# Key products and turned rows from one stream of matmuls, in a two-block image kernel

## The chip, the cores and the metric

The kernel runs on one core of a Trainium2 chip. A core has five engines with instruction streams of their own: TensorE (PE; the profile lists its weight loads apart, as PEld), VectorE (DVE), ScalarE (ACT), GpSimd (POOL) and SyncE (SP, which here only issues transfers). They share SBUF, and TensorE writes its products into PSUM, eight banks of 128 partitions x 512 float32 values. The metric is the device time of one execution in microseconds (us); lower is better.

## The reference

x is a batch of 8 images, each 256 channels x 128 x 128 pixels, float32. Two blocks follow each other:

```python
x = x + involution(gn(x), ...)         # per-pixel 3x3 weights from a small conv
x = x + linear_attention(gn(x), ...)

def linear_attention(x, Wq, bq, Wk, bk, Wv, bv):      # 8 heads of 32 channels
    q = softplus(proj(Wq, bq)); k = softplus(proj(Wk, bk)); v = proj(Wv, bv)
    kv = einsum('bpmn,bpcn->bpmc', k, v)              # sum over all pixels n
    norm = 1.0 / einsum('bpnc,bpc->bpn', q, sum(k) + EPS)
    return einsum('bpnm,bpmc,bpn->bpcn', q, kv, norm)
```

softplus(z) is computed in this kernel as max(z, 0) + ln(1 + exp(-|z|)). The change is in the part that makes k and sums its products with the normalised image over all pixels.

## The kernel before

The 8 images go through one after the other. For each there are three passes over the image X, which stays in SBUF: the involution (block 1), the **key pass** and the query pass (block 2). Each engine has its own hand-written program with the same loops, and semaphores tie them together; there is no scheduler, so the order on an engine is the order of the code. Below, u counts the 64 steps (`PAIRS`) of the key pass of one image; a step treats two image rows, 256 pixels, all 256 channels. Buffers and banks are double, with `par` = u % 2.

One step u of the key pass is, engine by engine:

- DVE `split_x`: normalises two rows of X into `xs` (two instructions, L833), casts them to a float16 high part (L836) and subtracts to get a float16 low part (L838). High and low part together are `x_parts`. SP stores `x_parts` to memory for the query pass.
- PE `k_of`: pixels x channels keys. For each 128-pixel half t and each channel half h three float16 matmuls accumulate high x high, high x low and low x high of image and key weights (`wk_parts`), 12 of 256 columns in all (L1120), into one bank, `KZ_BANK + par`, then signal `kz_mm`. After that four float32 transposes of `xs` against the unit matrix `ident` (L1128) write the normalised rows turned to pixels x channels into the bank `KT_BANK + par`, and signal `kt_mm`.
- DVE `k_bias`: scales the keys and adds the bias, from PSUM into `k_sb` (L846), and signals `kz_biased`.
- ACT `k_pair`: Abs, Exp and Ln over `k_act` (L514, L516, L518, in `softplus_log`, each behind a drain) and `kl_ready`; then a copy of the turned rows from PSUM into `xt_sb` (L565) and `kt_evac`.
- DVE `k_sum`: max(k, 0) plus the Ln result (L853), and `k_ready`.
- PE `kx_add`: keys times turned rows, summed over all steps in two banks (L1138). These are four float32 matmuls of 257 columns, which the trace records as eight.

The programs of the engines interleave the steps. PE runs k_of(u+1), kx_add(u), k_of(u+2), kx_add(u+1) and so on. DVE runs split_x(u+2), k_sum(u), k_bias(u+1), split_x(u+3), k_sum(u+1), k_bias(u+2). ACT runs k_pair(u), k_pair(u+1). POOL does nothing in this pass.

`act.drain()` and `dve.drain()` make an engine finish what it has issued before the next instruction starts. `x1_sums` holds sums that ACT gathers in block 1, and `stats` holds those that DVE gathers in the query pass for the next image. `wk_parts` is made once, before the first image.

Of the kernel before, what the change touches and what calls it, by code (L numbers as in the profile page):

```python
# [59 lines left out]
def two_block_kernel(nc, x, w1t, b1, wd, bd, w2t, b2, wk, bk, wq_in, wv_in, bq, bv, inside_in, turns_in, gmean_in, headmask_in, out,  # L60
# [4 lines left out]
    with ExitStack() as ctx:  # L65
# [13 lines left out]
        w2_s = sb("w2_s", [P, KW, 2 * NW // KW])  # L79
        wk_parts = sb("wk_parts", [P, 2, HALVES, CH], FP16)  # L80
        w_scale = sb("w_scale", [P, 4])
# [29 lines left out]
        y2 = sb("y2", [P, 2, 2, PADW])  # L111
        x1_sums = sb("x1_sums", [P, 2, HALVES, NB])
        x1_tot = sb("x1_tot", [P, 2, HALVES])
# [61 lines left out]
        Y_BANK, Y2_BANK = 2, 3  # L175
        KZ_BANK, KT_BANK, KX_BANK = 0, 2, 4
        QZ_BANK, NUM_BANK, OUT_BANK = 0, 2, 6
# [43 lines left out]
        kz_mm = sem("kz_mm")  # L221
        kt_mm = sem("kt_mm")
        kz_biased = sem("kz_biased")
# [218 lines left out]
        def _(act):  # L442
# [68 lines left out]

            def softplus_log(dst, z, scale=1.0):

                nc.scalar.activation(dst, z, ACT.Abs, scale=scale)  # L514
                act.drain()
                nc.scalar.activation(dst, dst, ACT.Exp, scale=-1.0)  # L516
                act.drain()
                return nc.scalar.activation(dst, dst, ACT.Ln, bias=1.0)  # L518

            nc.scalar.preload_act_table_set("natural_log_exp_and_others")  # L520
# [32 lines left out]
            def attention(i, last):  # L553
# [3 lines left out]
                def k_pair(u, par):  # L557
                    act.wait_ge(kz_biased, PAIRS * i + u + 1)
                    if not first(u, 2):
                        act.wait_ge(k_ready, PAIRS * i + u - 1)  # L560
                    softplus_log(k_act[:, par, :], k_sb[:, par, :, :].rearrange("p t m -> p (t m)")).then_inc(kl_ready, 1)
                    act.wait_ge(kt_mm, PAIRS * i + u + 1)
                    if not first(u, 2):
                        act.wait_ge(kx_done, PAIRS * i + u - 1)
                    nc.scalar.copy(xt_sb[:, par, :, 0:CH], ps[:, KT_BANK + par, :].rearrange("p (t m) -> p t m", t=2)  # L565
                                   ).then_inc(kt_evac, 1)

                k_pair(0, 0)
# [44 lines left out]
        def _(dve):  # L613
# [84 lines left out]
            for half in range(2):  # L698
                lane = slice(half * CR, (half + 1) * CR)
                for e in range(2):  # L700
                    for o in range(2):
# [3 lines left out]
                        for kw in range(KW):  # L705
# [3 lines left out]


            nc.vector.tensor_reduce(w_max[:, 0:1], wk_raw.rearrange("p h m -> p (h m)"), mybir.AxisListType.X, ALU.max,
                                    apply_absolute_value=True)
# [17 lines left out]
            dve.drain()  # L730
            nc.vector.tensor_copy(wk_parts[:, 0, :, :], wk_raw)
            nc.vector.tensor_copy(wq_parts[:, 0, :, :], wq_raw)
            dve.drain()
            nc.vector.tensor_tensor(wk_parts[:, 1, :, :], wk_raw, wk_parts[:, 0, :, :], ALU.subtract)
            nc.vector.tensor_tensor(wq_parts[:, 1, :, :], wq_raw, wq_parts[:, 0, :, :], ALU.subtract).then_inc(wq_made, 1)
# [77 lines left out]
            def attention(i, last):  # L813
# [13 lines left out]
                def split_x(u, par, half=None):  # L827

                    if not first(u, 2):
                        dve.wait_ge(kt_mm, PAIRS * i + u - 1)  # L830
                        dve.wait_ge(parts_stored[par], 16 * (NB * i + half))
# [9 lines left out]
                def k_bias(u, par):  # L841

                    dve.wait_ge(kz_mm, PAIRS * i + u + 1)
                    if not first(u, 2):
                        dve.wait_ge(kx_done, PAIRS * i + u - 1)
                    nc.vector.scalar_tensor_tensor(k_sb[:, par, :, :], ps[:, KZ_BANK + par, :].rearrange("p (t m) -> p t m", t=2), w_scale[:, 2:3],  # L846
                                                   bk_all[:, :].unsqueeze(1).to_broadcast([P, 2, CH]), ALU.mult, ALU.add).then_inc(kz_biased, 1)
# [114 lines left out]
        def _(pe):  # L962
# [144 lines left out]
            def attention(i, last):  # L1107
# [3 lines left out]
                def k_of(u, par):  # L1111

                    pe.wait_ge(xs_ready, PAIRS * i + u + 1)
                    if not first(u, 2):
                        pe.wait_ge(kz_biased, PAIRS * i + u - 1)
                    for t in range(2):
                        z = ps[:, KZ_BANK + par, t * CH:(t + 1) * CH]
                        for h in range(HALVES):
                            for xp, wp in ((0, 0), (0, 1), (1, 0)):
                                ins = mm(z, x_parts[:, par, xp, h, t * P:(t + 1) * P], wk_parts[:, wp, h, :],  # L1120
                                         start=(h == 0 and xp == 0 and wp == 0), stop=(h == 1 and xp == 1))
                    ins.then_inc(kz_mm, 1)
                    if not first(u, 2):
                        pe.wait_ge(kt_evac, PAIRS * i + u - 1)
                    for t in range(2):
                        for h in range(HALVES):
                            o = t * CH + h * P
                            ins = mm(ps[:, KT_BANK + par, o:o + P], xs[:, par, h, t * P:(t + 1) * P], ident,  # L1128
                                     start=True, stop=True, is_transpose=True)
                    ins.then_inc(kt_mm, 1)  # L1130

# [159 lines left out]
```

## Time and profile before

| | us |
|---|---|
| median of three runs (6511.63 to 6512.39) | 6511.64 |
| the profiled execution | 6513.59 |
| its span, first to last instruction | 6511.8 |
| PE busy | 6197.0 (95%) |
| PEld busy (weight loads) | 5178.5 (80%) |
| DVE busy | 5480.5 (84%) |
| ACT busy | 4614.3 (71%) |
| POOL busy | 3440.3 (53%) |

The profiled execution is 1.95 us above the median of the runs. The mean granted TensorE clock is 0.989 of full speed. Durations of matmuls in the profile are pipelined ones: each lasts longer than the distance to the next, so a sum of durations is no measure of what a group takes. The chain of work gives the distances.

### The profile page before, as it was taken

The page shows a single profiled execution, that of the slowest core. Times are in us where ns is not written, and L with a number is a line of the kernel's source. Part 1 is how long each engine was busy: PE and PEld are TensorE (multiplying, and loading weights), DVE is VectorE, ACT ScalarE, POOL GpSimd, SP SyncE. Part 2 cuts the span into 40 slices and gives each one's busy share as a digit, 9 for nine tenths or more (in the row PEclk, how much of TensorE's full clock was granted, in tenths as well). Part 3 has the DMA queues.
Part 4 walks back from the last instruction along what each step waited for, and adds up shares of the span by engine and source line. Part 5 has one row for each costly group of instructions (what it writes and reads, how often), then busy time and mean ns, then how long its engine had stood idle before and what let it go on. Part 6 is the DMA issues. An engine that isn't in the chain of part 4 may idle for free.

```text
span 6511.8 us, 150170 instructions
## 1 busy us (share of the span) xinstructions
PE 6197.0 (95%) x43796; PEld 5178.5 (80%) x43796; DVE 5480.5 (84%) x8147; ACT 4614.3 (71%) x8705; POOL 3440.3 (53%) x3076
## 2 busy tenths in 40 slices
PE   4999999999999999999999999999999999999999
PEld 3888778887788877888778887788877888788786
DVE  7998779987899868998689986898878988789875
ACT  3766877668776686766867669676696766967668
POOL 3980269703696036960379504794047940489304
PEclk9999999999999999999999999999999999999999
DMA  3002640026300272002720128101280012800125
GB/s 113 0 13 73 208 133 0 17 74 219 116 0 22 74 235 96 0 27 74 251 75 0 33 80 260 54 0 38 77 279 33 0 43 89 279 17 0 47 85 181
DMA packets 494898, 555.62 MB, mean 85 GB/s; under 512 B 26005, under 2 KB 291609, under 8 KB 494745
## 3 DMA queue, kind: packets, MB, share of 16 engines
q1 hardware_dynamic: 489032, 542.72, 26.6%
q10 hardware_dynamic: 5712, 11.01, 0.5%
q8 instruction: 77, 1.26, 0.1%
q14 instruction: 77, 0.62, 0.0%
HBM read 273.93 MB, written 268.70 MB: 83 GB/s over the span
## 4 chain that ended last, share of the span: by engine, by line
PE 67%; POOL 13%; issue 11%; DVE 4%; ACT 1%; DMA 1%; POOLq 1%; DVEq 1%; ACTq 0%; SPq 0%
PE ps L1138 14%; PE ps L1120 10%; PE ps L1160 9%; POOL place L403 9%; PE ps L1197 7%; PE ps L1048 7%; PE ps L1023 5%; PE ps L1208 3%; PE ps L1128 3%; POOL arena L396 3%; PE ps L1040 3%; PE ps L1002 2%; DVE arena L775 2%; PE ps L1011 2%; DMA X<-x_in 1%
## 5 line engine op out<-in xcount | busy, mean ns | idle before, releaser
L775 DVE TENSOR_TENSOR arena<-ps,arena 128x512 f32<-128x512 f32 (+2 forms) x2176 | 2367.1, 1150 | 1.4 <-issue 1.4
L428 POOL TENSOR_TENSOR arena<-arena 128x512 f32<-128x512 f32 x512 | 641.1, 1273 | 2709.3 <-ACT arena L592 2709.3
L403 POOL TENSOR_TENSOR place<-arena 128x768 f32<-128x768 f32 x1024 | 1870.1, 1826 | 34.9 <-DVE arena L775 31.0
L1138 PE MATMUL ps<-arena 128*128 128x257 f32 x4096 | 1011.2, 389 | 16.1 <-DVE arena L853 16.1
L1048 PE MATMUL ps<-turns,place 128*128 128x128 f32 x6144 | 856.0, 276 | 80.1 <-POOL place L408 40.7
L1138 PEld LDWEIGHTS ps<-arena 128*128 128x128 f32 x4096 | 737.0, 190 | 127.5 <-DVE arena L853 21.9
L1048 PEld LDWEIGHTS ps<-turns,place 128*128 128x128 f32 x6144 | 688.7, 141 | 145.9 <-POOL place L403 95.1
L396 POOL TENSOR_TENSOR arena<-w_last,arena 128x256 f32<-128x256 f32 x1024 | 637.5, 623 | 257.3 <-DVE w_last L767 257.3
L1120 PE MATMUL ps<-wk_parts,arena 128*128 128x256 f16 x6144 | 755.8, 273 | 3.6 <-DVE arena L838 3.6
L514 ACT ACTIVATE arena<-arena 128x512 f32<-128x512 f32 x512 | 323.1, 631 | 580.3 <-DVE arena L846 580.3
L1048 PE MATMUL ps<-turns,arena 128*128 128x128 f32 x5120 | 727.3, 273 | 2.7 <-DVE arena L775 2.7
L1120 PEld LDWEIGHTS ps<-wk_parts,arena 128*128 128x128 f16 x6144 | 599.0, 98 | 145.4 <-DVE arena L838 13.0
L1023 PE MATMUL ps<-y,wdiag 128*128 128x256 f32 x3072 | 708.8, 380 | 3.6 <-ACT y L465 3.6
L1048 PEld LDWEIGHTS ps<-turns,arena 128*128 128x128 f32 x5120 | 599.2, 143 | 30.7 <-issue 4.4
L1023 PEld LDWEIGHTS ps<-y,wdiag 128*128 128x128 f32 x3072 | 562.4, 190 | 76.6 <-ACT y L465 7.4
L1160 PE MATMUL ps<-arena,place 128*128 128x512 f16 x2560 | 619.8, 381 | 0.0
L1197 PE MATMUL ps<-arena 128*128 128x132 f32 x4096 | 522.3, 282 | 16.8 <-POOL arena L428 15.0
L495 ACT COPY arena<-ps 128x512 f32<-128x512 f32 x512 | 298.1, 584 | 318.6 <-PE ps L1011 301.9
L1197 PEld LDWEIGHTS ps<-arena 128*128 128x128 f32 x4096 | 485.4, 192 | 48.2 <-POOL arena L428 47.1
L917 DVE TENSOR_TENSOR X<-ps,X 128x1024 f32 (+1 forms) x256 | 313.4, 1224 | 203.2 <-PE ps L1208 203.2
L853 DVE SCALAR_TENSOR_TENSOR arena<-arena 128x512 f32<-128x512 f32 x512 | 354.5, 692 | 137.2 <-ACT arena L518 127.9
L506 ACT ACTIVATE unread<-X,gn_neg 128x512 bf16 (+1 forms) x512 | 370.0, 723 | 120.6 <-DVE X L751 46.0
(124 smaller groups left out, 10488.5 us busy)
## 6 DMA issues: line engine op xcount, KB each, us to landing
x_store<-arena SPq DMA_DIRECT2D x512, 256.0 KB, 2.3
out_dram<-X SPq DMA_DIRECT2D x256, 512.0 KB, 3.3
X<-x_in SPq DMA_DIRECT2D x235, 512.0 KB, 4.4
arena<-x_store SPq DMA_DIRECT2D x384, 256.0 KB, 3.1
place<-x_store SPq DMA_DIRECT2D x128, 256.0 KB, 3.7
arena<-x_in ACTq DMA_DIRECT2D x21, 512.0 KB, 4.9
X<-arena SPq DMA_DIRECT2D x21, 512.0 KB, 3.6
place<-wv_in SPq DMA_DIRECT2D x8, 256.0 KB, 2.8
```

What stands on the lines that cost most here:

```text
L396: nc.gpsimd.tensor_tensor(prod[:, r, TAPS - 1, :].rearrange("p (g c) -> p g c", c=GC), w_last[:, r // 2, r % 2, :].unsqueeze(2).to_broadca ...
L403: ins = nc.gpsimd.tensor_tensor(sums[:, r % 2, :, :], prod[:, r, 0:KW, :], prod[:, r, KW:2 * KW, :], ALU.add)
L428: nc.gpsimd.tensor_tensor(q_sb[:, par, h, :], q_sb[:, par, h, :], q_act[:, par, h, :], ALU.add).then_inc(q_ready, 1)
L506: ins = nc.scalar.activation(unread[:, :], xa, ACT.Square, bias=gn_neg[:, h:h + 1], accum_out=x1_sums[:, 1, h, bass.ds(b, 1)])
L775: return nc.vector.tensor_tensor(prod[:, r, lo:lo + n, :].rearrange("p (r k) (g c) -> p r k g c", r=rows, c=GC), ps[:, W_BANK + r // 2, w: ...
L853: nc.vector.scalar_tensor_tensor(k, k, 0.0, k_act[:, par, :], ALU.max, ALU.add).then_inc(k_ready, 1)
L1023: ins = mm(ps[:, Y2_BANK, 0:2 * COLS].rearrange("p (r c) -> p r c", r=2), wdiag[:, e, kw, :], y[:, par, e:e + 2, kw:kw + COLS], start=(e = ...
L1048: return mm(ps[:, INV_BANK + r // 2, o:o + P], source, turns[:, k % KW, :], start=start, stop=stop, is_transpose=True)
L1120: ins = mm(z, x_parts[:, par, xp, h, t * P:(t + 1) * P], wk_parts[:, wp, h, :], start=(h == 0 and xp == 0 and wp == 0), stop=(h == 1 and x ...
L1138: ins = mm(ps[:, KX_BANK + h, 0:XO], k_sb[:, par, t, h * P:(h + 1) * P], xt_sb[:, par, t, :], start=(first(u, 1) and t == 0), stop=(isinst ...
L1160: ins = mm(z, wq_parts[:, wp, ih, h * P:(h + 1) * P], q_parts[par][xp][:, ih, :], start=(xp == 0 and wp == 0 and ih == 0), stop=(xp == 1 a ...
L1197: ins = mm(ps[:, NUM_BANK + c, h * NUM_COLS:(h + 1) * NUM_COLS], q_sb[:, par, h, c * P:(c + 1) * P], kv_w[:, h, :], start=True, stop=True)
```

## The change

The four transposes of a step are gone. The float16 high part of the key weights is now laid out as `wk_high`, three blocks side by side in one row of 640 columns: the weights of channel half 1 (256 columns), the unit matrix (128), and the weights of channel half 0 (256). A matmul whose moving side is 384 columns of it writes keys and turned rows at once. Each 128-pixel half t has a bank of its own, with the turned rows of channel half 0 in columns 0 to 127, the keys in 128 to 383, and the turned rows of half 1 in 384 to 511. High part and low part of the image both run over the unit matrix, and so their sum, the turned row, is built up in PSUM. The low part of the weights, `wk_low`, is 256 columns wide as before.

`k_of` now waits for `kz_biased` and `kt_evac` of step u-2 before its first matmul, and signals `kz_mm` once, behind its last. `kt_mm` is gone: `split_x` waits for `kz_mm` in its place. On ACT the copy of the turned rows stands between Abs and Exp. `x1_sums` now lies in the memory of `stats`.

```diff
-        wk_parts = sb("wk_parts", [P, 2, HALVES, CH], FP16)
+        wk_high = sb("wk_high", [P, 2 * CH + P], FP16)
+        wk_low = sb("wk_low", [P, HALVES, CH], FP16)
...
-        x1_sums = sb("x1_sums", [P, 2, HALVES, NB])
+        x1_sums = stats[:, :, :, :].rearrange("p h t s -> p (h t s)")[:, 0:2 * HALVES * NB].rearrange("p (s h t) -> p s h t", s=2, h=HALVES)
...
-        KZ_BANK, KT_BANK, KX_BANK = 0, 2, 4
+        KZ_BANK, KX_BANK = 0, 4
...
-            def softplus_log(dst, z, scale=1.0):
-
-                nc.scalar.activation(dst, z, ACT.Abs, scale=scale)
-                act.drain()
-                nc.scalar.activation(dst, dst, ACT.Exp, scale=-1.0)
-                act.drain()
-                return nc.scalar.activation(dst, dst, ACT.Ln, bias=1.0)
-
...
                     act.wait_ge(kz_biased, PAIRS * i + u + 1)
                     if not first(u, 2):
                         act.wait_ge(k_ready, PAIRS * i + u - 1)
-                    softplus_log(k_act[:, par, :], k_sb[:, par, :, :].rearrange("p t m -> p (t m)")).then_inc(kl_ready, 1)
-                    act.wait_ge(kt_mm, PAIRS * i + u + 1)
+                    nc.scalar.activation(k_act[:, par, :], k_sb[:, par, :, :].rearrange("p t m -> p (t m)"), ACT.Abs)
                     if not first(u, 2):
                         act.wait_ge(kx_done, PAIRS * i + u - 1)
-                    nc.scalar.copy(xt_sb[:, par, :, 0:CH], ps[:, KT_BANK + par, :].rearrange("p (t m) -> p t m", t=2)
+                    nc.scalar.copy(xt_sb[:, par, :, 0:CH].rearrange("p t (h n) -> p t h n", h=HALVES),
+                                   ps[:, KZ_BANK + 2 * par:KZ_BANK + 2 * par + 2, :].rearrange("p t (b n) -> p t b n", n=P)[:, :, 0:4:3, :]
                                    ).then_inc(kt_evac, 1)
+                    act.drain()
+                    nc.scalar.activation(k_act[:, par, :], k_act[:, par, :], ACT.Exp, scale=-1.0)
+                    act.drain()
+                    nc.scalar.activation(k_act[:, par, :], k_act[:, par, :], ACT.Ln, bias=1.0).then_inc(kl_ready, 1)
...
-            nc.vector.tensor_copy(wk_parts[:, 0, :, :], wk_raw)
+            for h in range(HALVES):
+                nc.vector.tensor_copy(wk_place(h), wk_raw[:, h, :])
+            nc.vector.tensor_copy(wk_high[:, CH:CH + P], ident)
...
-            nc.vector.tensor_tensor(wk_parts[:, 1, :, :], wk_raw, wk_parts[:, 0, :, :], ALU.subtract)
+            for h in range(HALVES):
+                nc.vector.tensor_tensor(wk_low[:, h, :], wk_raw[:, h, :], wk_place(h), ALU.subtract)
...
                 def split_x(u, par, half=None):
                     if not first(u, 2):
-                        dve.wait_ge(kt_mm, PAIRS * i + u - 1)
+                        dve.wait_ge(kz_mm, PAIRS * i + u - 1)
...
-                    nc.vector.scalar_tensor_tensor(k_sb[:, par, :, :], ps[:, KZ_BANK + par, :].rearrange("p (t m) -> p t m", t=2), w_scale[:, 2:3],
+                    nc.vector.scalar_tensor_tensor(k_sb[:, par, :, :], ps[:, KZ_BANK + 2 * par:KZ_BANK + 2 * par + 2, P:P + CH], w_scale[:, 2:3],
...
                     pe.wait_ge(xs_ready, PAIRS * i + u + 1)
                     if not first(u, 2):
                         pe.wait_ge(kz_biased, PAIRS * i + u - 1)
-                    for t in range(2):
-                        z = ps[:, KZ_BANK + par, t * CH:(t + 1) * CH]
-                        for h in range(HALVES):
-                            for xp, wp in ((0, 0), (0, 1), (1, 0)):
-                                ins = mm(z, x_parts[:, par, xp, h, t * P:(t + 1) * P], wk_parts[:, wp, h, :],
-                                         start=(h == 0 and xp == 0 and wp == 0), stop=(h == 1 and xp == 1))
-                    ins.then_inc(kz_mm, 1)
                     if not first(u, 2):
                         pe.wait_ge(kt_evac, PAIRS * i + u - 1)
                     for t in range(2):
+                        bank = KZ_BANK + 2 * par + t
                         for h in range(HALVES):
-                            o = t * CH + h * P
-                            ins = mm(ps[:, KT_BANK + par, o:o + P], xs[:, par, h, t * P:(t + 1) * P], ident,
-                                     start=True, stop=True, is_transpose=True)
-                    ins.then_inc(kt_mm, 1)
+                            both, wide = ps[:, bank, h * P:h * P + CH + P], wk_high[:, (1 - h) * CH:(1 - h) * CH + CH + P]
+                            high, low = (x_parts[:, par, n, h, t * P:(t + 1) * P] for n in range(2))
+                            if h == 0:
+                                mm(both, high, wide, start=True, stop=False)
+                            else:
+                                mm(ps[:, bank, P + CH:], high, wide[:, CH:], start=False, stop=False)
+                                mm(ps[:, bank, P:P + CH], high, wide[:, 0:CH], start=False, stop=False)
+                            mm(ps[:, bank, P:P + CH], high, wk_low[:, h, :], start=False, stop=False)
+                            ins = mm(both, low, wide, start=False, stop=(h == 1))
+                    ins.then_inc(kz_mm, 1)
```

The order of instructions at two places follows; in these rows "arena" is the memory that holds `xs`, `x_parts`, `k_sb`, `k_act` and `xt_sb`, "ps" is PSUM, and a wait behind a row is one that the instruction is issued with.

ScalarE, one step in the loop of the key pass, before:

```order
L560 REGISTER_ALU [waits kz_biased]
L514 ACTIVATE arena<-arena 128x512 [waits k_ready]
L516 ACTIVATE arena<-arena 128x512
L518 ACTIVATE arena<-arena 128x512
L565 COPY arena<-ps 128x2x256 [waits kx_done,kt_mm]
```

And the same step after:

```order
L552 REGISTER_ALU [waits kz_biased]
L553 ACTIVATE arena<-arena 128x512 [waits k_ready]
L556 COPY arena<-ps 128x2x256 [waits kx_done]
L560 ACTIVATE arena<-arena 128x512
L562 ACTIVATE arena<-arena 128x512
```

The copy moved from behind Ln, the third ACTIVATE, to a place between Abs and Exp, the first and second.

TensorE, one step in the loop of the key pass (k_of, then kx_add of the step before), before:

```order
L1115 REGISTER_ALU [waits xs_ready]
L1120 MATMUL ps<-wk_parts,arena 128x256 [waits kz_biased]
L1120 MATMUL ps<-wk_parts,arena 128x256 x11
L1128 MATMUL ps<-turns,arena 128x128 [waits kt_evac]
L1128 MATMUL ps<-turns,arena 128x128 x3
L1134 ISA
L1138 MATMUL ps<-arena 128x257 [waits kt_evac,k_ready]
L1138 MATMUL ps<-arena 128x257 x3
```

And after, the first 128-pixel half of k_of; the second repeats its seven rows without the waits:

```order
L1118 REGISTER_ALU [waits xs_ready]
L1127 MATMUL ps<-wk_high,arena 128x384 [waits kt_evac,kz_biased]
L1131 MATMUL ps<-wk_low,arena 128x256
L1132 MATMUL ps<-wk_high,arena 128x384
L1129 MATMUL ps<-wk_high,arena 128x128
L1130 MATMUL ps<-wk_high,arena 128x256
L1131 MATMUL ps<-wk_low,arena 128x256
L1132 MATMUL ps<-wk_high,arena 128x384
```

Sixteen matmuls became fourteen, and the wait for `kt_evac` moved from the transposes to the head of the step.

## Rows read from the trace of the kernel before

**Rows 1.** The page: instructions by line, busy us, mean ns, idle time before them.
```profile
L1138 PE MATMUL ps<-arena 128*128 128x257 f32 x4096 | 1011.2, 389 | 16.1 <-DVE arena L853 16.1
L514 ACT ACTIVATE arena<-arena 128x512 f32<-128x512 f32 x512 | 323.1, 631 | 580.3 <-DVE arena L846 580.3
```
**Rows 2.** The chain that ended last, mid key pass: start us, us, what.
```profile
592.99 1.31 PE ps L1120 x12
594.30 0.44 PE ps L1128 x4
594.74 1.85 PE ps L1138 x8
596.58 1.31 PE ps L1120 x12
597.89 0.44 PE ps L1128 x4
598.33 1.78 PE ps L1138 x8
```
**Rows 3.** Timeline, mid key pass: start us, us, engine line [idle before].
```profile
600.95 0.69 DVE L853 SCALAR_TENSOR_TENSOR arena<-arena 128x512 f32<-128x512 f32 x1 [0.26 <-ACT arena L518]
601.56 0.74 DVE L846 SCALAR_TENSOR_TENSOR arena<-ps,w_scale,bk_all 128x512 f32<-128x512 f32 x1
601.70 2.00 PE L1138 MATMUL ps<-arena 128*128 128x257 f32 x8
602.41 0.63 ACT L514 ACTIVATE arena<-arena 128x512 f32<-128x512 f32 x1 [1.02 <-DVE arena L846]
603.11 0.63 ACT L516 ACTIVATE arena<-arena 128x512 f32<-128x512 f32 x1
603.53 1.47 PE L1120 MATMUL ps<-wk_parts,arena 128*128 128x256 f16 x12
603.65 0.69 DVE L838 TENSOR_TENSOR arena<-arena 128x512 f16<-128x512 f32 x1
603.81 0.63 ACT L518 ACTIVATE arena<-arena 128x512 f32<-128x512 f32 x1
604.35 0.57 ACT L565 COPY arena<-ps 128x512 f32<-128x512 f32 x1
604.48 0.69 DVE L853 SCALAR_TENSOR_TENSOR arena<-arena 128x512 f32<-128x512 f32 x1
605.15 0.75 DVE L846 SCALAR_TENSOR_TENSOR arena<-ps,w_scale,bk_all 128x512 f32<-128x512 f32 x1
606.01 0.63 ACT L514 ACTIVATE arena<-arena 128x512 f32<-128x512 f32 x1 [1.08 <-DVE arena L846]
```
**Rows 4.** Timeline, first step of an image's key pass.
```profile
473.63 0.75 DVE L846 SCALAR_TENSOR_TENSOR arena<-ps,w_scale,bk_all 128x512 f32<-128x512 f32 x1
474.42 0.63 ACT L514 ACTIVATE arena<-arena 128x512 f32<-128x512 f32 x1 [5.73 <-DVE arena L846]
476.48 0.69 DVE L853 SCALAR_TENSOR_TENSOR arena<-arena 128x512 f32<-128x512 f32 x1
477.08 0.75 DVE L846 SCALAR_TENSOR_TENSOR arena<-ps,w_scale,bk_all 128x512 f32<-128x512 f32 x1
477.86 0.63 ACT L514 ACTIVATE arena<-arena 128x512 f32<-128x512 f32 x1 [0.94 <-DVE arena L846]
```
**Rows 5.** Line 514 in the first image: count, ns min/median/max, first and last start.
```profile
L514 ACT ACTIVATE arena<-arena x64: 629/630/635, 474.4 to 698.5; 128x512 f32<-128x512 f32 x64
```
**Rows 6.** The chain in the query pass: 512 float16 columns.
```profile
743.33 2.59 PE ps L1160 x12
```
**Rows 7.** Windows: length, PE, PEld, DVE, ACT, POOL busy, PEclk, DMA share, GB/s.
```profile
466.00:471.50 5.50, 4.60 (x8) 2.27 (x8) 3.41 (x17) 0.69 (x4) 0.00 (x0) 0.50 0.26 92
500.00:680.00 180.00, 180.00 (x1220) 155.57 (x1218) 161.63 (x304) 120.04 (x203) 0.00 (x0) 1.00 0.25 73
```
**Rows 8.** Groups of instructions from 500 to 680 us: weight loads and the copy.
```profile
L1138 PEld LDWEIGHTS ps<-arena 128*128 128x128 f32 x402 | 72.2, 189 | 10.5
L1120 PEld LDWEIGHTS ps<-wk_parts,arena 128*128 128x128 f16 x612 | 59.7, 98 | 13.3
L565 ACT COPY arena<-ps 128x512 f32<-128x512 f32 x51 | 29.1, 570 | 0.0
L1128 PEld LDWEIGHTS ps<-turns,arena 128*128 128x128 f32 x204 | 23.9, 141 | 0.6
```
**Rows 9.** The page: one ScalarE read of PSUM with scale and bias from memory.
```profile
L580 ACT ACTIVATE arena<-ps,bq_s,w_scale 128x512 f32<-128x512 f32 x512 | 397.7, 777 | 71.7 <-PE ps L1160 55.6 <-issue 11.6
```

More of the change, by code:

```diff
@@ L221, in two_block_kernel @@
         kz_mm = sem("kz_mm")
-        kt_mm = sem("kt_mm")
         kz_biased = sem("kz_biased")
@@ L708, in _, with wk_place @@
             in_parts(b2_parts, b2_row[:, :], NW, EDGES).then_inc(init_done, 1)
+            def wk_place(h):
+                return wk_high[:, CH + P:] if h == 0 else wk_high[:, 0:CH]
             nc.vector.tensor_reduce(w_max[:, 0:1], wk_raw.rearrange("p h m -> p (h m)"), mybir.AxisListType.X, ALU.max,
```

## The prediction

> **What bounds the kernel now.** The change touches the key pass alone, so I read first how many steps that pass has and how long one takes, and then what sets that length. Line 514, the Abs of a step, runs 512 times in all [rows 1], 64 times in an image. In the first image it starts at 474.4 for the first time and at 698.5 for the last [rows 5]: 224.1 us over 63 distances, 3.557 us a step. So the key passes take 512 x 3.557 = 1821 us of the 6513.6 us of the profiled execution, and 0.01 us on each step is worth 5.1 us.
>
> The chain that ended last puts the whole pass on TensorE [rows 2]: 12 key matmuls in 1.31 us, 4 transposes in 0.44, 8 records of kx_add in 1.78 or 1.85. That is 3.53 to 3.60 us a step without a gap. Read alone, it says that TensorE is the bound and that only its work counts.
>
> The timeline says that a second loop is just as long [rows 3]. Follow one step: k_bias (line 846) starts at 601.56, Abs at 602.41 (0.85 later), Exp at 603.11 (0.70), Ln at 603.81 (0.70), k_sum (line 853) at 604.48 (0.67), and the next k_bias at 605.15 (0.67). Each of them waits for the one before, on DVE by program order and between DVE and ACT by semaphores. The sum is 3.59 us. ACT stands idle for 1.02 and 1.08 us ahead of Abs, and the row names k_bias as what ended it. This idle time is not free: it is the time in which DVE has the turn. How short can the loop be? In the first step of a pass k_sum starts at 476.48 and k_bias at 477.08, 0.60 later [rows 4], and the whole turn from one Abs to the next is 477.86 - 474.42 = 3.44. In the middle of the pass Abs comes 0.85 behind k_bias and not 0.79, since the step there goes through two waits one behind the other. So the serial loop alone takes 3.44 + 0.06 = 3.50 to 3.52 us, TensorE takes 3.53 or a little more, and together they give 3.557. Two loops are tied, and the one that the chain of work doesn't show is 0.04 us short of the bound.
>
> **TensorE's part of the change.** Removed per step are 12 matmuls of 256 float16 columns and 4 float32 transposes: 1.31 + 0.44 = 1.75 us [rows 2]. Added are 6 of 384 columns, 6 of 256 and 2 of 128. Twelve of 256 columns take 1.31 us, 109 ns each; twelve of 512 take 2.59, 216 ns each [rows 6]; that is 0.418 ns a column on top of 2 ns. So 384 columns cost 162 ns and 128 cost 56. The sum is 6 x 162 + 6 x 109 + 2 x 56 = 1.74 us: TensorE's stream stays as long as it was. For the short matmuls no row has the same form. They lie between 56 ns and the 109 ns of a float32 transpose of 128 columns, as the float16 weight load of 98 ns [rows 8] may not be hidden behind 56. I take 56, because the matmuls on either side are long; the other end adds 0.11 us. The Trainium skill, "TensorE: Matmul & The Clock Gate", section Back-to-back issue gap, states some 81 ns for a sustained pair of weight load and matmul at 128 columns; by it k_of would take 1.79 us and not 1.74. No row here shows such a pair, and the sum doesn't use it.
>
> What does change on TensorE is when `kz_mm` fires: behind all 1.74 us, not behind the first 1.31. k_bias of step u+1 starts at the later of two times, both counted from the start of k_sum(u-1). By TensorE: kx_add(u-1) starts 0.75 behind it, takes 1.83, k_of(u+1) takes 1.74, and from the end of such a group to k_bias it is 605.15 - 603.53 - 1.31 = 0.31 [rows 3]: 4.63 us. I come back to the other below.
>
> **ScalarE's part.** The copy takes 0.57 us [rows 8] and stood behind Ln. There it ran beside k_sum and k_bias on DVE, from 604.35 to 604.92, in ACT's idle time. Its cover was that turn of DVE. Now it stands between Abs and Exp, inside the loop, and this cover is gone. The price from rows 3: an instruction without a drain ahead of it follows 0.54 us behind the one before (Ln 603.81, copy 604.35), then the copy's 0.57, then the drain, 603.11 - 602.41 - 0.63 = 0.07. Abs to Exp becomes 1.18 us and was 0.70: **0.48 us more on every step**. Below zero it can't go, as Exp needs the drain and the drain needs the copy. The new form of the copy reads two banks in four runs and may differ; its least is what it is, and at the 0.63 of Abs it adds 0.06.
>
> The serial loop is now 3.52 + 0.48 = 4.00 us. TensorE's path to k_bias (4.63) stands against 0.60 + 4.00 = 4.60 by the loop: tied again to within 0.03. TensorE's own stream is 3.53 long and gets a gap of about half a microsecond per step. I take 4.02 us a step.
>
> **DVE and the rest.** k_bias and the copy read the same count of values. split_x waits for `kz_mm` where k_bias ahead of it has already waited for it: nothing. DVE has 0.26 us of idle ahead of k_sum [rows 3], which only grows. TensorE's wait for `kt_evac` of step u-2 at the head of k_of is met long before: that copy now ends ahead of Exp and no longer behind Ln, and kx_add(u-2), which needs it too, runs ahead of k_of(u). The writes of `x_parts` get more time. The rebuilt weights are a few DVE instructions while the first image loads. `x1_sums` in the memory of `stats` moves no instruction.
>
> **The sum.** (4.02 - 3.557) x 512 = 237 us. At the head of each of 8 passes the first k_bias waits 0.43 us more, 3.4 us. Together 240.5 us. The profiled execution, 6513.59, would become 6754; the median of runs is 1.95 below it, so 6511.6 + 240.5 = **6752 us**, 3.7% slower.
>
> Bounds: at the least, the loop is 3.44 + 0.48 = 3.92 us, which gives 0.363 x 512 + 3 = 189 us and 6700. At the most, the copy adds 0.06 and the short matmuls at 109 ns add 0.05 (0.11 on a path that spans two steps): 4.13 us, 297 us, and 6808.
>
> **The rivals.**
>
> 1. *The copy is dear in its new form.* Four runs over two banks, priced like ScalarE's dearest read of 512 values from PSUM, 777 ns [rows 9]: 0.21 us more, 4.23 us a step, 6511.6 + 348 = 6860. Against it: that row's extra operands come from memory, and the copy has none. Chance 0.06.
>
> 2. *The clock falls.* With a gap in each step TensorE might be granted less. Ahead of the pass, where it has just stood idle and then has sparse work, the grant is 0.50, the 1.2 GHz level; in the pass it is 1.00 [rows 7]. If it stayed low, TensorE's 3.53 us would be 7.06 or so, 512 x 3.5 = 1790 us more, 8300. Against it: TensorE would still stream for 3.5 of every 4.0 us, and no gap is longer than half a microsecond. Chance 0.02.
>
> 3. *The loop through DVE and ACT is slack.* If DVE's 0.26 us of idle and ACT's 1.0 us were real slack, the copy would be hidden and TensorE's equal stream would decide: 6509 to 6515. It would need the serial loop to be at most 3.557 - 0.48 = 3.08 us, and rows 4 show it at 3.44 where nothing on TensorE holds it. Chance 0.03.
>
> 4. *Faster: weight loads are what TensorE is short of.* A step has 12 x 98 + 8 x 189 + 4 x 141 = 3.25 us of them [rows 8], and 14 x 98 + 8 x 189 = 2.88 after, as the float32 loads of the transposes go. If they set the pace, each step would be 0.37 us shorter: 6511.6 - 189 = 6322. The mechanism lies in k_of on TensorE, and it decides only if Abs to Abs can fall under 3.53. Rows 2 speak against it: the time of a key matmul, 109 ns, follows its columns and not its 98 ns load. Should the copy be hidden as in rival 3, a step could fall to 3.52 and the time to about 6493. The Trainium skill, "Trainium Kernel Development and Optimization", section Best Practices, has the weight-load share as the measure of how near TensorE is to its limit; here it is 155.6 of 180 us [rows 7], 86%. By that rule the change would gain. Chance 0.02.
>
> **How the numbers follow.** The forecast, a serial loop of about 4.0 us, has the other 0.87. The range from 6700 to 6810 is made of its bounds. Leaving out rivals 1 to 4 and some of my own error, it should hold the time 8 times in 10. A measurement of this kernel can tell 0.2%, 13 us, from no change. Slower: 0.87 + 0.06 + 0.02 = 0.95. Same: 0.03. Faster: 0.02.
>
> **What the profile after would show.** Abs starts 64 times an image with 4.0 us between them, 253 us from first to last. Abs to copy is 0.54, copy to Exp 0.64, Ln to k_sum 0.67. ACT's idle time ahead of Abs stays near 1.0 us, and DVE's ahead of k_sum grows to about 0.7. The key matmuls of a step take 1.74 us, and TensorE is idle ahead of kx_add for 0.4 to 0.5 us, put down to k_sum. The grant stays at 1.00. If Abs to Abs is 3.56 the loop had slack and I am wrong; if it is well over 4.1, look first at the copy's duration, then at the distance from the last key matmul to k_bias.

## The result and the profile after

| | us |
|---|---|
| before, median of four runs (6511.63 to 6514.24) | 6512.02 |
| changed, median of four runs (6761.72 to 6766.66) | 6763.27 |
| ratio, with its 95% interval | 1.0386 [1.0373, 1.0398] |
| forecast (range) | 6752 (6700 to 6810) |
| profiled execution: time, span, clock | 6762.56, 6760.8, 0.987 |

The changed kernel is 3.9% slower. First, how long a step of the key pass takes. This is the Abs of the first image: count, nanoseconds min/median/max, first and last start.

```profile
L553 ACT ACTIVATE arena<-arena x64: 629/630/635, 473.5 to 728.2; 128x512 f32<-128x512 f32 x64
```

Before [rows 5], 63 distances took 224.1 us; now they take 254.7. The timeline of one step in the middle of the pass answers to [rows 3] (start us, us, engine line, and idle time before it):

```profile
602.16 0.69 DVE L856 SCALAR_TENSOR_TENSOR arena<-arena 128x512 f32<-128x512 f32 x1 [0.74 <-ACT arena L562]
602.77 0.75 DVE L849 SCALAR_TENSOR_TENSOR arena<-ps,w_scale,bk_all 128x512 f32<-128x512 f32 x1
602.91 2.00 PE L1141 MATMUL ps<-arena 128*128 128x257 f32 x8 [0.28 <-DVE arena L856]
603.63 0.63 ACT L553 ACTIVATE arena<-arena 128x512 f32<-128x512 f32 x1 [1.50 <-DVE arena L849]
604.16 0.57 ACT L556 COPY arena<-ps 128x512 f32<-128x512 f32 x1
604.75 0.33 PE L1127 MATMUL ps<-wk_high,arena 128*128 128x384 f16 x1
604.82 0.63 ACT L560 ACTIVATE arena<-arena 128x512 f32<-128x512 f32 x1
605.51 0.63 ACT L562 ACTIVATE arena<-arena 128x512 f32<-128x512 f32 x1
606.18 0.69 DVE L856 SCALAR_TENSOR_TENSOR arena<-arena 128x512 f32<-128x512 f32 x1 [0.61 <-ACT arena L562]
606.33 0.33 PE L1132 MATMUL ps<-wk_high,arena 128*128 128x384 f16 x1
606.79 0.75 DVE L849 SCALAR_TENSOR_TENSOR arena<-ps,w_scale,bk_all 128x512 f32<-128x512 f32 x1
607.65 0.63 ACT L553 ACTIVATE arena<-arena 128x512 f32<-128x512 f32 x1 [1.51 <-DVE arena L849]
```

Go around the serial loop: k_bias 602.77, Abs 603.63 (0.86), copy 604.16 (0.53), Exp 604.82 (0.66), Ln 605.51 (0.69), k_sum 606.18 (0.67), k_bias 606.79 (0.61): 4.02 us, of which Abs to Exp is 1.19 and was 0.70. DVE now stands idle for 0.61 to 0.74 us ahead of k_sum (0.26 or less before), and TensorE waits for k_sum ahead of every kx_add.

The second thing to see is the path through TensorE. From k_sum at 602.16 over kx_add (602.91) and the fourteen key matmuls (604.75 to the last at 606.33) to k_bias at 606.79 is 4.63 us. k_bias comes just then.

The page's groups (busy us, mean ns, idle before) show the waiting by its totals:

```profile
L1141 PE MATMUL ps<-arena 128*128 128x257 f32 x4096 | 1026.4, 393 | 158.6 <-DVE arena L856 158.6
L553 ACT ACTIVATE arena<-arena 128x512 f32<-128x512 f32 x512 | 323.1, 631 | 811.6 <-DVE arena L849 811.6
L856 DVE SCALAR_TENSOR_TENSOR arena<-arena 128x512 f32<-128x512 f32 x512 | 354.5, 692 | 386.1 <-ACT arena L562 386.1
```

Abs itself is as long as it was, 631 ns; its idle time went from 580.3 to 811.6 us, and that of kx_add from 16.1 to 158.6 [rows 1]. The chain that ended last no longer runs along TensorE in the key pass, as it did in [rows 2]; it goes around:

```profile
598.75 0.76 DVE arena L849
599.62 0.63 ACT arena L553
600.25 0.47 ACTq L559
600.72 0.08 issue
600.80 0.63 ACT arena L560
601.50 0.64 ACT arena L562
602.16 0.70 DVE arena L856
602.91 2.00 PE ps L1141 x8
604.91 0.16 PE ps L1127
```

The queue piece "ACTq L559" (0.47 us) is the drain behind Abs and copy: what ScalarE waits for there is its own copy.

### The profile page after: what moved, and what is told of

Read it like the earlier page. It is cut to its first block, busy times and chain, and to the rows that moved or that the text cites. A ratio compares the mean times of both kernels' runs of the same rounds, so it can differ in the third digit from the quotient of the medians.

```text
span 6760.8 us, 148094 instructions
## 1 busy us (share of the span) xinstructions
PE 6305.7 (93%) x42772; PEld 5013.7 (74%) x42772; DVE 5467.2 (81%) x8150; ACT 4609.3 (68%) x8705; POOL 3440.6 (51%) x3076
## 4 chain that ended last, share of the span: by engine, by line
PE 45%; POOL 14%; issue 13%; ACT 12%; DVE 9%; ACTq 4%; POOLq 1%; DMA 1%; DVEq 1%; SPq 0%
POOL place L403 8%; PE ps L1051 8%; PE ps L1141 8%; PE ps L1026 5%; PE ps L1200 5%; PE ps L1163 4%; DVE arena L849 3%; POOL arena L396 3%; DVE arena L856 3%; PE ps L1132 3%; PE ps L1043 3%; ACT arena L562 3%; ACT arena L553 2%; ACT arena L560 2%; POOL arena L428 2%
## 5 line engine op out<-in xcount | busy, mean ns | idle before, releaser
L403 POOL TENSOR_TENSOR place<-arena 128x768 f32<-128x768 f32 x1024 | 1869.7, 1826 | 37.6 <-DVE arena L778 30.8
L1141 PE MATMUL ps<-arena 128*128 128x257 f32 x4096 | 1026.4, 393 | 158.6 <-DVE arena L856 158.6
L553 ACT ACTIVATE arena<-arena 128x512 f32<-128x512 f32 x512 | 323.1, 631 | 811.6 <-DVE arena L849 811.6
L1132 PE MATMUL ps<-wk_high,arena 128*128 128x384 f16 x2048 | 670.5, 327 | 0.0
L1131 PE MATMUL ps<-wk_low,arena 128*128 128x256 f16 x2048 | 560.6, 274 | 0.0
L576 ACT ACTIVATE arena<-ps,bq_s,w_scale 128x512 f32<-128x512 f32 x512 | 397.6, 777 | 73.9 <-PE ps L1163 54.4
```

The source lines that it names most:

```text
L403: ins = nc.gpsimd.tensor_tensor(sums[:, r % 2, :, :], prod[:, r, 0:KW, :], prod[:, r, KW:2 * KW, :], ALU.add)
L1131: mm(ps[:, bank, P:P + CH], high, wk_low[:, h, :], start=False, stop=False)
L1132: ins = mm(both, low, wide, start=False, stop=(h == 1))
L1141: ins = mm(ps[:, KX_BANK + h, 0:XO], k_sb[:, par, t, h * P:(h + 1) * P], xt_sb[:, par, t, :], start=(first(u, 1) and t == 0), stop=(isinst ...
```

## Experiments

The question was which of two things the change costs: the copy's place on ScalarE, or the later signal of the key products on TensorE; and what had held the kernel before. All times are medians, each with the ratio to runs of the kernel before on the same chip (6514.3 us for the first four, 6517.4 for the next three, 6518.8 for the last two). "A step" is the mean distance between the starts of two Abs (two Exp in experiment 9) over the 504 distances of a trace; it was 3.56 us before and 4.02 after the change.

### 1. The changed kernel with the copy behind Ln again

```diff
                     nc.scalar.activation(k_act[...], k_sb[...], ACT.Abs)
-                    nc.scalar.copy(xt_sb[...], ps[...]).then_inc(kt_evac, 1)
                     act.drain()
                     nc.scalar.activation(..., ACT.Exp, scale=-1.0)
                     act.drain()
                     nc.scalar.activation(..., ACT.Ln, bias=1.0).then_inc(kl_ready, 1)
+                    nc.scalar.copy(xt_sb[...], ps[...]).then_inc(kt_evac, 1)
```

> The changed kernel with the copy of the turned rows put back behind Ln; everything on TensorE stays changed. Theory A (two loops, both of which the change lengthened): the serial loop falls back to 3.52 us a step, and what is left is the path over two steps through TensorE: k_sum to k_bias 4.63 us (it was 4.20 before the change), then Abs, Exp, Ln to k_sum 2.92 us; 7.55 / 2 = 3.78 us a step, 0.24 x 512 = 122 us under the changed kernel, about 6640 us. Theory B (the copy alone costs; the later signal of the key products is covered): 3.55 us a step, about 6522. Theory C (the wide matmuls or their banks cost, not the copy): no change, 6763.

Measured: 6633.5 us, 1.0187 [1.0170, 1.0204], a step 3.77 us. Theory A holds, B and C fall. About half of the loss is gone with the copy and half stays. The timeline shows what the other half is:

```profile
601.49 0.74 DVE L849 SCALAR_TENSOR_TENSOR arena<-ps,w_scale,bk_all 128x512 f32<-128x512 f32 x1
602.35 0.63 ACT L553 ACTIVATE arena<-arena 128x512 f32<-128x512 f32 x1 [1.02 <-DVE arena L849]
604.41 0.69 DVE L856 SCALAR_TENSOR_TENSOR arena<-arena 128x512 f32<-128x512 f32 x1
605.51 0.75 DVE L849 SCALAR_TENSOR_TENSOR arena<-ps,w_scale,bk_all 128x512 f32<-128x512 f32 x1 [0.41 <-PE ps L1132]
606.38 0.63 ACT L553 ACTIVATE arena<-arena 128x512 f32<-128x512 f32 x1 [1.52 <-DVE arena L849]
609.90 0.63 ACT L553 ACTIVATE arena<-arena 128x512 f32<-128x512 f32 x1 [1.03 <-DVE arena L849]
```

Every second k_bias now waits 0.41 us for the last key matmul (L1132). From Abs to Abs it is 4.03 us here, and 3.52 in the next step: a path that is 7.55 us long and spans two steps.

### 2. The kernel before with the copy between Abs and Exp

```diff
-                    softplus_log(k_act[...], k_sb[...]).then_inc(kl_ready, 1)
+                    nc.scalar.activation(k_act[...], k_sb[...], ACT.Abs)
                     act.wait_ge(kt_mm, PAIRS * i + u + 1)
                     ...
                     nc.scalar.copy(xt_sb[...], ps[...]).then_inc(kt_evac, 1)
+                    act.drain()
+                    nc.scalar.activation(..., ACT.Exp, scale=-1.0)
+                    act.drain()
+                    nc.scalar.activation(..., ACT.Ln, bias=1.0).then_inc(kl_ready, 1)
```

> The kernel before with the copy between Abs and Exp and nothing else changed: the other half of the change alone. Theories A and B: the serial loop is 3.52 + 0.48 = 4.00 us, the path through TensorE (4.20 + 3.40) / 2 = 3.80, so 4.00 decides: 0.445 x 512 = 228 us more, 6740 and a few us for the ends of the passes. Theory C: 6512, as the old matmuls are in place.

Measured: 6753.2 us, 1.0369 [1.0351, 1.0386], a step 4.02 us in the mean: 4.01 in four of the images and 4.03 in three, in which the granted clock fell once. The time is some 10 us above the expected one. The old matmuls with the new place of the copy give nearly the whole loss. With experiment 1: either half alone costs, 1.9% and 3.7%, and together they cost 3.9%. The two don't add, since each lengthens a loop of its own, and the longer loop decides.

### 3. The kernel before with its key signal behind the transposes

```diff
                             for xp, wp in ((0, 0), (0, 1), (1, 0)):
                                 ins = mm(z, x_parts[...], wk_parts[...], ...)
-                    ins.then_inc(kz_mm, 1)
                     ...
                             ins = mm(ps[:, KT_BANK + par, o:o + P], xs[...], ident, ...)
-                    ins.then_inc(kt_mm, 1)
+                    ins.then_inc(kz_mm, 1)
```

> The kernel before, but the semaphore of the key products is raised behind the four transposes and no longer ahead of them, 0.44 us later; all work stays. Theory A: k_sum to k_bias is 4.20 + 0.44 = 4.64, plus 2.92, by two: 3.78 us a step, 0.22 x 512 = 114 us more, about 6628. Theory B: the signal has cover, 6512 to 6516.

With `kt_mm` gone, split_x waits for `kz_mm`, and the wait ahead of the copy, which `kz_mm` now covers, is left out.

Measured: 6639.7 us, 1.0193 [1.0176, 1.0210], a step 3.78 us. No work was added on any engine, and 125 us are lost, because a semaphore fires 0.44 us later. The expected 6628 was 12 us short: the longer steps account for some 110 us, as forecast, and the rest lies outside them. The waits from 500 to 680 us (engine and line, what it waited for, us in total, times, longest) name the place:

```profile
DVE arena L844 <- PE ps L1125: 9.8, 24, 0.4
```

L844 is k_bias and L1125 the transposes, behind which the signal now stands. 24 of the 47 steps in this stretch wait for 0.4 us: every second one, as in experiment 1.

### 4. The kernel before with a second copy behind the first

```diff
                     nc.scalar.copy(xt_sb[...], ps[...]).then_inc(kt_evac, 1)
+                    nc.scalar.copy(k_dead[...], bk_all[...])
```

> The kernel before with a second copy of 512 values on ScalarE, of a constant into a buffer nobody reads, behind the first copy and outside the serial loop. Theories A and B: it fits in the 1.0 us in which ScalarE waits for k_bias and costs nothing, 6512. Rival, ScalarE is short of time: 0.54 us a step, 277 us, 6789.

Measured: 6512.5 us, 0.9998 [0.9988, 1.0008]. Another copy of 512 values on every step, 0.62 us long, is free behind Ln. A copy of 0.57 us between Abs and Exp costs 3.7%, by experiment 2.

### 5 and 6. Both kernels with four buffers and a step more between the engines

The same edit was made to the changed kernel (5) and to the kernel before (6). Keys and turned rows have four buffers each and not two; DVE runs k_bias(u+1) ahead of k_sum(u), and TensorE k_of(u+2) ahead of kx_add(u). In the loops, which are written out by fours:

```diff
-                    split_x(2 * j, 0, j)
-                    k_sum(2 * j - 2, 0)
-                    k_bias(2 * j - 1, 1)
+                        split_x(SLOTS * j + k, k % 2, 2 * j + k // 2)
+                        k_bias(SLOTS * j + k - 1, (k - 1) % SLOTS)
+                        k_sum(SLOTS * j + k - 2, (k - 2) % SLOTS)
...
-                    k_of(2 * j, 0)
-                    kx_add(2 * j - 1, 1)
+                        k_of(SLOTS * j + k, k % 2)
+                        kx_add(SLOTS * j + k - 2, (k - 2) % SLOTS)
```

The waits for `kx_done` ahead of k_bias and of the copy ask for step u-4 where they asked for u-2.

> The changed kernel with four buffers for keys and turned rows and with DVE and TensorE one step further apart: DVE runs k_bias(u+1) ahead of k_sum(u), TensorE runs k_of(u+2) ahead of kx_add(u). No step then waits for Abs, copy, Exp and Ln of the same step; all work stays, the copy between Abs and Exp too. Theory A: neither loop is left, TensorE's stream decides, 1.74 + 1.78 = 3.52 us a step: 0.50 x 512 = 254 us under the changed kernel, 6500 to 6515. Theory C (the wide matmuls or the order on ScalarE cost time as such): it stays near 6763.

> The kernel before with the same four buffers and the same distance between the engines. Theory A: TensorE's stream decides here too, 1.31 + 0.44 + 1.78 = 3.53 us a step where it was 3.557: 14 us under the kernel before, about 6498, and within 5 us of the changed kernel with deeper buffers, as the two streams are equally long. Rival (the stream of the change is shorter in truth, since 14 matmuls stand for 16): the changed kernel with deeper buffers is 0.2% or more ahead of this one.

Measured: 6457.7 us for the changed kernel, 0.9908 [0.9893, 0.9924], and 6459.2 us for the kernel before, 0.9912 [0.9898, 0.9925]. Theory A has the order of things right: the loss of 3.9% is gone with the copy still between Abs and Exp, and the two kernels are alike. The forecast was off by some 50 us for 5 and 40 us for 6, and to the good side. The chain of experiment 6 shows why:

```profile
594.99 1.74 PE ps L1144 x8
596.72 1.31 PE ps L1126 x12
598.03 0.44 PE ps L1134 x4
598.47 1.74 PE ps L1144 x8
```

kx_add takes 1.74 us here. It took 1.78 or 1.85 in the kernel before [rows 2], for the same eight records. The difference appears only where its operands come late, so it is no part of TensorE's own work, though the chain had counted it to the matmuls; whether it is a wait or a first weight load that nothing hides, these rows don't tell. TensorE's stream with operands early is 1.31 + 0.44 + 1.74 = 3.48 us a step (the rounded parts add up to 3.49). Against 3.56 that is 0.08 x 512 = 41 of the 58 to 60 us gained. Most of the rest is at the heads of the passes, which the forecast had left out: kx_add had 16.1 us of idle time ahead of it [rows 1], 13.8 of them ahead of the first one of each pass, and has none in experiment 6, where k_of has 7.3 us and had 3.6. The changed kernel's step in experiment 5 is 3.48 us in the middle of a pass too:

```profile
597.53 1.74 PE ps L1147 x8
601.01 1.73 PE ps L1147 x8
```

So the fourteen new matmuls and the old twelve with four transposes are worth the same on TensorE, and both of these versions beat the kernel before by 0.9%.

### 7. The changed kernel with matmuls in the first gap of a pass

```diff
                 k_of(1, 1)
+                keep_busy(INV_BANK + 1, 4)
                 kx_add(0, 0)
```

> The changed kernel with four matmuls of 384 float32 columns, whose result nobody reads, between the second k_of of a pass and the first kx_add, where TensorE stands idle for 2.4 us. In two of eight images of the changed kernel's trace the granted clock falls behind this gap and one step takes 5.7 us where the others take 4.0. If the gap is the cause: no image has such a step, 1.7 us saved for each that had one, some 3 us in all, 6755 to 6763. If it is not: two or so of eight images have it again.

`keep_busy` runs four matmuls of 384 float32 columns whose result nobody reads.

Measured: 6765.9 us, 1.0381 [1.0365, 1.0397], the same as the changed kernel within the interval, and above the 6755 to 6763 expected. No image has a long step of 5.68 us; one has 4.5 and five have 4.1. That agrees with the gap as the cause, and is not a proof: only two of eight images had such a step without the extra matmuls, so that none of eight has it could be chance (0.75 to the eighth power is 0.10). A gain of 3 us is too small to be told.

### 8. The kernel before with half of its transposes

```diff
-                    for t in range(2):
+                    for t in range(1 if not first(u, 2) else 2):
                         for h in range(HALVES):
                             o = t * CH + h * P
                             ins = mm(ps[:, KT_BANK + par, o:o + P], xs[...], ident, ...)
```

> The kernel before without the two transposes of the second 128-pixel half from the third step on (half of the turned rows stays old, so the result is a different one): TensorE has 0.22 us less of work a step, 3.26 us, and both loops through DVE and ScalarE are untouched. Theory A (the kernel before is held by the path over two steps, (4.20 + 2.92) / 2 = 3.56 us, in which the transposes have no part): no change, 6512 to 6517. Rival, the one that the prediction leaned on (TensorE's stream of 3.53 holds the kernel before, the loops are only nearly as long): the loops' own 3.50 to 3.52 a step would decide, 20 to 25 us less, 6490.

Measured: 6518.4 us, 0.9999 [0.9990, 1.0008], a step 3.56 us. TensorE has 0.22 us less to do in each step and the kernel takes the same time to within 0.1%. This is the run that tells what held the kernel before. With TensorE eased, the chain leaves it and shows the path that had been there all along:

```profile
595.31 2.00 PE ps L1138 x8
597.31 1.32 PE ps L1120 x12
598.70 0.06 issue
598.76 0.76 DVE arena L846
599.62 0.63 ACT arena L514
600.32 0.63 ACT arena L516
601.02 0.64 ACT arena L518
601.68 0.70 DVE arena L853
602.42 1.79 PE ps L1138 x7
```

kx_add of one step, the key matmuls of the next step but one, k_bias, Abs, Exp, Ln, k_sum, kx_add again: 602.42 - 595.31 = 7.11 us for two steps, 3.56 each.

### 9. The kernel before without Abs

```diff
             def softplus_log(dst, z, scale=1.0):
-                nc.scalar.activation(dst, z, ACT.Abs, scale=scale)
-                act.drain()
-                nc.scalar.activation(dst, dst, ACT.Exp, scale=-1.0)
+                nc.scalar.activation(dst, z, ACT.Exp, scale=-1.0)
```

> The kernel before without Abs (exp(-z) in place of exp(-|z|), a different result): 0.70 us less in the loop from k_bias to k_sum, and TensorE as before. Theory A: the serial loop is 2.8 us, the path over two steps (4.20 + 2.22) / 2 = 3.21, so TensorE's own stream decides; without waits it is 1.31 + 0.44 + 1.74 = 3.48 us as in the deeper kernels: 0.08 x 512 = 41 us less, 6475. Rival (TensorE's stream of 3.53 to 3.56 is what holds the kernel before): 6500 to 6517.

Measured: 6479.7 us, 0.9943 [0.9929, 0.9956], a step 3.49 us. The expected 6475 was 41 us below an earlier median of the kernel before; against the 6518.8 of the runs beside it the gain is 39 us. TensorE's work is untouched and the time falls until TensorE's 3.48 us are reached. Experiments 8 and 9 are a pair: less work on TensorE gave nothing, less latency on ScalarE gave 0.6%.

## Why the prediction was right, and where it was not

**The outcome.** Forecast 6752, measured 6763, inside the range; the rivals fell, with one remark below on the clock.

**The price of the copy held.** 0.48 us from Abs to Exp were forecast and 0.49 measured (1.19 against 0.70). The copy in its new form of four runs over two banks takes 567 ns (median) and took 570 [rows 8]: rival 1 has no ground. Experiment 2, with the old form of the copy, has the same step of 4.01 us.

**TensorE's sum held.** k_of was forecast at 1.74 us, and from 604.75 it runs 1.58 us to the start of its last matmul of 384 columns, to which 0.16 belong. The two short matmuls take the 56 ns of the straight line; in the chain of the changed kernel the next one follows 0.05 to 0.06 us behind:

```profile
605.35 0.06 PE ps L1129
605.40 0.11 PE ps L1130
```

The Trainium skill, "TensorE: Matmul & The Clock Gate", section Back-to-back issue gap, has some 81 ns for a matmul of 128 columns in a sustained stream of weight loads and matmuls. This case's trace doesn't show that for a short matmul between longer ones, and no run here has a stream of short ones.

**The path to k_bias held to the hundredth.** 4.63 us were worked out and 4.63 are in the timeline. A step in the middle of the pass was forecast at 4.02 and is 4.02.

**The step that failed is the one on what bounds the kernel now.** It concerns the kernel before. The prediction said that TensorE takes 3.53 us or a little more, and that its stream and the serial loop of 3.50 to 3.52 are tied and give 3.557 together. Neither is the bound. TensorE needs 3.48 (experiments 5, 6 and 9), and taking 0.22 off it changes nothing (experiment 8). The bound is a third path, over two steps and three engines: k_sum(u-1), kx_add(u-1), k_of(u+1), k_bias(u+1), ScalarE, k_sum(u+1). Its length before is 605.15 - 600.95 = 4.20 us to k_bias and 608.07 - 605.15 = 2.92 us on to k_sum, from the timeline of [rows 3] carried one row further:

```profile
608.07 0.69 DVE L853 SCALAR_TENSOR_TENSOR arena<-arena 128x512 f32<-128x512 f32 x1 [0.26 <-ACT arena L518]
```

That is 7.12 us for two steps, 3.56 a step, which is what was measured. Experiment 3 made this path alone 0.44 us longer, and the step grew from 3.56 to 3.78 us, by half of it. The prediction worked out the first part of this path for the changed kernel, compared it with one turn of the serial loop, and stopped. It did not close the path into a loop and divide by the two steps. For the changed kernel this did no harm, and that was luck: (4.63 + 3.40) / 2 = 4.02 happens to be as long as the serial loop of 4.00. But it hid that the later key signal has a price of its own, 1.9% (experiments 1 and 3), and the list of rivals has no case for it.

**The ends of the passes were sized too small.** The two spans are 249.0 us apart. The 504 distances inside the passes account for 231.1 of that (forecast 233), and 17.9 lie outside, where the forecast had 7 (3.4, and 3.7 for the last step of each pass). From the last Abs of a pass to the last L580 of the query pass (L576 in the changed kernel) there are 12.0 us more over the eight images, of which 3.9 are the last step's copy; the other 8 lie in the query pass, whose work the change doesn't touch. From the last L403 of an involution to the first Abs there are 7.0 us more, twice the 3.4 of the forecast. The involutions themselves, first to last L403, are 3.3 us longer, and the remaining stretches 4.4 shorter. Experiments 1 and 2 have the longer query pass too, experiment 8 has not. Why it is longer is open.

**Two marks of the profile after were wrong.** ScalarE's idle time ahead of Abs was to stay near 1.0 us and is 1.50: with the copy moved away from behind Ln, the 0.5 us in which it had filled the wait are free. TensorE's idle time ahead of kx_add was to be 0.4 to 0.5 and is shown as 0.28 for the matmuls and 0.61 for their weight loads; the modelled ends of the matmuls lie late.

**Rival 2, the clock,** did appear, in another place and size. Behind the first gap of a pass the grant fell in two of the eight images. It cost one step of 5.68 us in each, 3.3 us in all, and not 1790. The kernel before has such a fall too, in its eighth image, where the second distance is 5.09 us and not 3.57. Inside the key passes the clock thus accounts for some 2 us of the 251.

**Rival 4** is refuted by its own measure. In a stretch of 180 us weight loads are busy for 121.7 us now and were for 155.6 [rows 7], and the kernel is slower. Experiments 5 and 6 put it plainer: with TensorE as the bound, the streams with 2.88 and with 3.25 us of weight loads a step both take 3.48 us. The Trainium skill, "Trainium Kernel Development and Optimization", section Best Practices, judges how far TensorE is from its limit by that share, beside the share of its peak arithmetic; here it went from 86% to 68% in the slower kernel, and the trace agrees that TensorE is further from its limit now. It was the bound in neither kernel.

## What to carry to other kernels

Where two or more engines hand a step to one another, list every closed path, also those that reach over two steps, add up start-to-start distances along each and divide by the steps it spans; the longest of these is the time of a step, and an engine that the chain shows as busy throughout may still have slack. Work that is moved into the longest of them costs nearly its full length however idle its engine is (here 0.49 of 0.57 us), and a semaphore on it that fires later costs its delay divided by the steps, without any work being added (here 0.44 us by two). More buffers and one more step between the engines bought more here, 0.9% with every instruction of the step kept, than leaving out Abs (0.6%) or half of the transposes (nothing).

## What the runs showed of the hardware

A chain "without a gap" on TensorE contained time that is not its own work. The eight records of kx_add took 1.78 or 1.85 us in the kernel before and 1.74 in experiments 5, 6 and 9, where their operands are ready early. So 0.04 to 0.11 us a step came from late operands, and no row calls them idle.

The granted clock fell inside a pass. In the first image of the changed kernel the first kx_add waits 2.37 us for the first k_sum (1.44 before). Windows of that stretch (length, busy of PE, PEld, DVE, ACT, POOL, then PEclk):

```profile
473.00:476.80 3.80, 1.43 (x13) 0.85 (x11) 2.99 (x7) 2.36 (x4) 0.00 (x0) 1.00 0.31 88
476.80:479.00 2.20, 2.20 (x8) 1.73 (x9) 2.05 (x5) 1.48 (x3) 0.00 (x0) 0.82 0.31 91
479.00:481.40 2.40, 2.40 (x11) 1.38 (x10) 1.01 (x2) 0.88 (x2) 0.00 (x0) 0.50 0.37 109
481.40:484.00 2.60, 2.60 (x16) 2.03 (x15) 1.51 (x4) 0.88 (x2) 0.00 (x0) 0.96 0.00 0
```

TensorE was busy for 1.43 of 3.80 us, then got half its clock, the 1.2 GHz level, for some 2.4 us or more although it had work throughout. With four matmuls in the gap (experiment 7, where kx_add starts 3.7 us later) the stretch that answers to the third stays at the full clock:

```profile
482.50:484.90 2.40, 2.32 (x17) 1.63 (x15) 1.71 (x3) 0.86 (x2) 0.00 (x0) 1.00 0.37 109
```

The kernel before has the same fall once, in its eighth image, behind a wait of 3.32 us for the first k_sum (1.44 to 1.52 in the others):

```profile
6097.50:6101.00 3.50, 3.01 (x7) 2.45 (x8) 3.17 (x7) 2.23 (x4) 0.00 (x0) 0.53 0.25 75
```

The length of the gap alone doesn't decide it. Of four images of the changed kernel with a wait of 2.37 us the grant fell in two, and in experiment 2 it fell in three images with waits of 1.98 to 2.01 us and not in one with 2.02. What else it takes is open.
